# Placing the parts of the attention scores' operands on spread instead of adjacent partitions

**Profile.** One profiled execution on the slowest core, in us unless ns is written; L12 is line 12 of the kernel. 1 busy time (PEld: TensorE's weight loads), 2 busy tenths in 40 slices (PEclk: granted clock), 3 DMA queues, 4 the chain that ended last, 5 costly groups with the idle time before them and its releaser, 6 DMA issues.

```text
span 1010.0 us, 12843 instructions; the slowest of 8 cores (998.6 to 1010.0 us)
## 1 busy us (share of the span) xinstructions
PE 806.5 (80%) x4796; PEld 570.5 (56%) x4796; DVE 564.8 (56%) x1343; ACT 407.9 (40%) x899; POOL 221.0 (22%) x282
## 2 busy tenths in 40 slices
PE   5000489989966999997889998999979977878998
PEld 4000355665654666566656875568734665447777
DVE  4999667566588866853642225431243436445452
ACT  1300135655555365653345333353323422444332
POOL 3445554144014234410000000000000210012111
PEclk9555599998997899999799998899966997798888
DMA  7930000000000000001010021000220021000000
GB/s 202 301 97 0 0 1 1 2 1 1 1 0 2 1 1 1 1 1 32 11 23 1 1 32 24 10 2 1 32 33 2 2 31 29 6 1 1 1 1 11
DMA packets 18623, 22.73 MB, mean 23 GB/s; under 512 B 4608, under 2 KB 15488, under 8 KB 18304
## 3 DMA queue, kind: packets, MB, share of 16 engines
q1 hardware_dynamic: 18560, 21.90, 9.6%
HBM read 15.14 MB, written 0.26 MB: 15 GB/s over the span
## 4 chain that ended last, share of the span: by engine, by line
PE 52%; DVE 24%; ACT 5%; DMA 5%; POOL 5%; SPq 5%; issue 4%; DVEq 0%; POOLq 0%; ACTq 0%
PE psum L472 7%; PE psum L1769 5%; DMA qk<-arena 5%; PE psum L1750 5%; SPq L947 5%; PE psum L1289 4%; PE psum L499 3%; PE psum L1050 3%; PE psum L1361 2%; PE psum L1075 2%; PE psum L480 2%; DVE arena L674 2%; DVE maxima L1147 2%; PE psum L1259 2%; PE psum L1025 2%
## 5 line engine op out<-in xcount | busy, mean ns | idle before, releaser
L472 PE MATMUL psum<-L0a_wqkv,ident 128*128 128x192 f32 x778 | 178.4, 372 | 5.8 <-DMA L0a_wqkv<-in_L0a_wqkv 5.8
L472 PEld LDWEIGHTS psum<-L0a_wqkv,ident 128*128 128x128 f32 x778 | 144.8, 216 | 25.2 <-issue 23.3
L426 POOL TENSOR_SCALAR rstd<-mv 128x2 f32<-128x2 f32 (+3 forms) x56 | 12.8, 228 | 606.8 <-DVE mv L413 383.5
L1147 DVE TENSOR_REDUCE maxima<-psum 128x4 f32<-128x1024 f32 (+1 forms) x64 | 71.8, 1151 | 90.1 <-PE psum L1025 89.8
L922 ACT ACTIVATE arena<-psum 128x512 f32<-128x512 f32 (+1 forms) x128 | 69.8, 570 | 79.5 <-PE psum L1075 79.0
L480 PE MATMUL psum<-ident,tok 128*128 128x128 f32 x52 | 11.6, 310 | 102.5 <-DVE tok L652 83.3
L1792 ACT ACTIVATE arena<-psum 128x512 f32<-128x512 f32 x64 | 37.1, 596 | 75.3 <-PE psum L1769 75.3
L480 PEld LDWEIGHTS psum<-ident,tok 128*128 128x128 f32 x52 | 6.2, 151 | 108.2 <-DVE tok L652 83.9
L1750 PE MATMUL psum<-arena,L1f_w 128*128 128x256 f32 x256 | 66.7, 387 | 0.0
L1769 PE MATMUL psum<-arena,L1f_w 128*128 128x256 f32 x256 | 65.9, 384 | 0.0
L1432 ACT ACTIVATE arena<-psum,maxima 128x128 f32<-128x128 f32 (+1 forms) x128 | 49.1, 392 | 27.2 <-DVE maxima L1500 26.7
(11 more groups left out here) (375 smaller groups left out, 1662.5 us busy)
## 6 DMA issues: line engine op xcount, KB each, us to landing
qk<-arena SPq DMA_DIRECT2D x96, 64.0 KB
L1f_w<-in_L1f_w SPq DMA_DIRECT2D x2, 2048.0 KB, 15.4
L0f_wqkv<-in_L0f_wqkv SPq DMA_DIRECT2D x2, 768.0 KB, 8.4
L3b_dec<-in_L3b_dec SPq DMA_DIRECT2D x1, 768.0 KB, 7.9
L0f_w<-in_L0f_w SPq DMA_DIRECT2D x2, 341.0 KB, 8.6
L0a_w<-in_L0a_w SPq DMA_DIRECT2D x2, 256.0 KB, 5.6
L0f_wo<-in_L0f_wo SPq DMA_DIRECT2D x2, 256.0 KB, 8.2
L2f_w<-in_L2f_w SPq DMA_DIRECT2D x2, 256.0 KB, 8.8
```

Of the source, the lines that this page charges most:

```text
L472: pe.matmul(bank(s, quiet[s], 192, 320), w["ident"][:], w["L0a_wqkv"][:, 0:192], start=True, stop=True, skip_group_check=True)
L1147: dve.tensor_reduce(maxima[s][:, at:at + 4].rearrange("p (i h) -> p h i", h=2), psum[s][:, first * BANK:(first + 2) * BANK].rearrange("p ( ...
```

**Starting point.**

| what | before |
|---|---|
| median of 3 runs | 1015.54 us |
| the profiled execution's own time | 1011.75 us |
| its span on the slowest core (all cores: 998.6 to 1010.0 us) | 1010.0 us |
| busy: TensorE, VectorE, ScalarE, GpSimd | 80%, 56%, 40%, 22% |
| share of the chain that ended last: DMA `qk<-arena`, SyncE's issue at L947 | 5%, 5% |
| transfers `qk<-arena` of 64.0 KB | 96 |
| one issue at L947, median | 614 ns |
| transfer `ident`, 64.0 KB, issue to landing | 2.0 us |
| second of 40 slices (weights are loaded): DMA busy share, rate | 0.9 or more, 301 GB/s |

**Task.**

```python
q = jnp.einsum('bse,hde->bhsd', x, Wq) + bq[None, :, None, :]
k = jnp.einsum('bse,hde->bhsd', x, Wk) + bk[None, :, None, :]
scores = jnp.einsum('bhsd,bhtd->bhst', q, k) / jnp.sqrt(jnp.asarray(D, x.dtype))
w = jax.nn.softmax(scores, axis=-1)
```

**Patch.** Before, pair `c` went to the eight adjacent partitions from `8 * c` in its half. Now pairs 0 to 3 go to every fourth of the first 32 partitions, beginning at `c`, and pairs 4 and 5 to every second of the next 16. The same 48 rows of each half are filled; only their order differs, and it is the same on both sides of the product.

```diff
+        def part_rows(r, c):
+
+            return slice(r + c, r + c + 29, 4) if c < 4 else slice(r + 28 + c, r + 28 + c + 15, 2)
+
         def place_pair(sp, s, c):
 
             parts = att_split(s)[2]
...
-                sp.dma_start(qk[s][r + 8 * c:r + 8 * c + 8].rearrange("p i side n -> p i (side n)"),
+                sp.dma_start(qk[s][part_rows(r, c)].rearrange("p i side n -> p i (side n)"),
                              part_row(parts, c)[r:r + 64, :]).then_inc(placed.sem, 16)
```

**After the run.** New time over old: 0.9661, so faster.

The changed kernel takes 980.77 us, the median of 4 runs (974.13 to 980.83), against 1015.9 us of the kernel before (1015.31 to 1017.21): a ratio of 0.9661, with a 95% interval of 0.9615 to 0.9706.

What follows compares the result with a forecast made beforehand. TensorE was held up by late landings of the placing transfers, 23.3 us idle; about 21 us could be won, a quarter returning as other waits, leaving 16 us. Predicted 1000 us, with 8 chances in 10 between 990 and 1016 us.

Steps and rivals of the forecast that it cites:

- Transfers to eight adjacent partitions ran slowly: Transfers placing q and k parts: 10.4 GB/s per busy engine now, against 19 to 21 GB/s where weights are loaded.
- The issue of one every 0.65 us: SyncE, stage shown: a transfer every 0.65 us; number, size and issue stay, so the 7.9 us of issuing stay.
- the backlog: DMA queue of a stage's twelve transfers: about 0.25 us builds up per issue, 3 us at the end; spreading removes it.
- the 2.3 us that were forecast: Last landing of a stage's transfers: falls from 5 to 6 us to about 2.3 us after its issue.
- 23.3 us of waiting: TensorE's idle time before first score products in eight attention stages: 18.9 us in six waits, 4.4 us in two.
- the forecast said 21: Eight attention stages: each wins up to 3.5 us, no more than its wait, leaving about 21 of 23.3 us.
- about a quarter would come back as other waits: TensorE: a quarter of the about 21 us won returns as waits for VectorE's maxima and for SyncE, making 16 us.
- The sum: Eight attention stages: about 21 us of transfer waits won, less a quarter returning as other waits, makes 16 us.
- ports as the reason: Placing transfers: four adjacent partitions share one DMA port, so a target of eight reaches two ports now.

**Why the prediction was wrong: the waits were right, their price in clock was left out.**

**The main cause.** The spread targets let the last of a stage's twelve transfers land 2.4 us after its issue instead of 5 to 6 us. That took away TensorE's waits for them (about 23 us to 2.5 us), and with the waits the slow products that followed them. From the first of these transfers to the end, an undisturbed core needed 535.97 us before and 498.92 us after: 15.7 us less idle time and 21.4 us less busy time for the same instructions, at a granted clock of 0.95 instead of 0.91.

**What held.** Transfers to eight adjacent partitions ran slowly, 88 and 100 ns of engine time a packet in two stages; spread, 49 and 51 ns. The issue of one every 0.65 us stayed as it was, the backlog went, and the landing of 2.39 us is the 2.3 us that were forecast. Of 23.3 us of waiting 20.8 us went; the forecast said 21. It estimated that about a quarter would come back as other waits, and that 16 us of idle time would remain won. On the undisturbed core the waits for transfers fell by 20.1 us, those for VectorE's maxima rose by 3.7 us (16.4 to 20.1), and 15.7 us of idle time went.

**What failed.** The sum ended with the idle time: it took products as equally long with and without a wait ahead of them. They were not. In one stage, behind 3.32 us of waiting, four products took 2.07 us together, and without the wait the same four took 1.13 us; in the 5 us after the first stage's wait of 4.51 us the clock read 0.50, the 1.2 GHz level, and 1.00 ahead of the wait. The missing term is 21.4 us on that core (17 to 22 us between cores), larger than the whole forecast of 16 us. The profile before had it in sight: its row of granted clocks (tenths, 40 slices) has sixes, sevens and eights in seven of the slices 19 to 35, where the attention stages lie. TensorE was busy 80% of the span, so its clock sets the time of much of the work. The Trainium skill (TensorE: Matmul & The Clock Gate, "Part 1: The HAM clock gate") says that the clock is halved for an engine that was idle; the 0.50 after the wait agrees.

```profile
PEclk9555599998997899999799998899966997798888
```

**How the runs show it.** With the spread targets kept but all transfers issued late, so that the last one landed some 2 to 3 us later, the waits came back to 17.5 us, the busy time to 463.6 us and the clock to 0.91; the kernel took 1002.18 us. With adjacent targets and slow packets (86 ns), but eight transfers instead of twelve (two pairs left out), the landing was early, one wait of 1.7 us was left, and the kernel took 979.34 us at 446.2 us of busy time. So the moment of landing decides, not the targets as such. With adjacent targets, the late landing, and the wait filled with 62 extra products, the kernel's own products needed about 450 us instead of 466 us (medians of four undisturbed cores): the clock is lost by standing idle. That kernel won only 7 us (1007.81 us), since filling a wait keeps the clock but does not end the wait.

**Why spread targets are quicker.** Eight targets on every second of 16 partitions gave 50 ns a packet and 980.83 us, the same as on every fourth. The Trainium skill (SBUF — State Buffer, "Door 1: The DMA port swizzle") puts four neighbouring partitions on one of 16 DMA ports; by it a transfer wrote to two ports before, and to four or eight now. The slow and the quick rate agree with that; that eight ports were no quicker than four (51 and 50 ns) does not follow from the number of ports alone. No run here had eight targets apart from each other in only two such groups, so ports as the reason are argued and not shown; that adjacency costs and every second partition suffices is measured.

**What to carry to other kernels.**

A wait of TensorE can cost more than its length, through the slower products behind it: read the granted clock in the stretch after each wait, and price the products there at the full clock too. Not every wait does so: behind the second stage's wait of 1.15 us the eight score products took 0.61 us, as with no wait. For a transfer that follows many others, look first at the rate of the issue and the engine time of a packet; what counts is when the last one lands, and slow packets cost nothing when that is early enough. Many partitions' rows that arrive in any order can be interleaved over the partitions for nothing, if both operands of the product use the same order.

**What was not expected of the hardware.**

The time of a packet fell in one step: about 100 ns with eight adjacent targets, 50 ns with every second and 51 ns with every fourth partition (two thirds of the transfers), for packets of some 0.9 KB on average, all in the third stage. And in some runs the granted clock of some cores of a die reads 0.81 steadily for the last 90 us, while TensorE is about as busy as on the others (32.7 of 35 us on core 5 before, 31.3 on core 1); cores 4 to 7 before show it, and their stretch from the first issue takes 540 to 545 us where cores 0 to 3 need 532 to 536 us. No run here says why.
